# A language-model layer on eight cores: wide products at the head, P's mean on TensorE, and a reordered far end of the head

### Which function is being tuned?

```python
h = einsum('bse,me->bsm', E[x], P)            # E: 32000 x 128, P: 512 x 128
# indices run up to 127998; those past the table read its last row
def attn(x):                                  # x = layernorm(h), 16 heads of 32
    q, k, v, a, g = split(x @ w_in.T, 5)
    q = q * rsqrt(mean(q * q, per head) + eps)
    k = tanh(k); a = clip(sigmoid(a + 2.0), 0.6, 0.9995); u = k * v
    # per chunk of 64 tokens:
    prefix = cumprod(a_c); acc = cumsum(u_c / maximum(prefix, 1e-6))
    states = prefix * (state + acc); state = states[-1]
    y = sigmoid(g) * (q * memory) + (1 - sigmoid(g)) * v
    return y @ w_out.T
h = h + attn(layernorm(h))
def ffn(x):                                   # Wg, Wu: 4096 x 512, Wd: 512 x 4096, dequantized
    gate, up = x @ Wg.T, x @ Wu.T
    return (gelu_tanh(gate) * up) @ Wd.T
h = h + ffn(layernorm(h))
```

### What was edited?

The last row and the iota are multiplied with 128 rows instead of one: `last_row` becomes a tile of 128 partitions, zeroed by GpSimd, of which the DMA fills the first, and the identity compares iota times 128 with the sum. P's mean comes from four accumulated products of P's blocks, and VectorE's reduction is gone. Of the five products of zeros, two instead of four stand ahead of the iota, four instead of one behind it. The Gram matrix goes ahead of fold 0. At the far end of the head, `open_sum(0)` goes ahead of the last piece, and on VectorE the low scaling of the second matrix and the magnitudes go behind parts of the second tile's layer norm.

```diff
--- before.py
+++ after.py
@@ -58,7 +58,7 @@
 PT_BANK, GRAM_BANK, Q_BANK, MEAN_BANK, EMB_BANK = 0, 1, 0, 3, 4
 WARM_BANK, IOTA_BANK, LAST_BANK = 5, 6, 7
 X2_BANK, GATE_BANK = 2, 4
-WARM_FIRST, WARM_SECOND = 4, 1
+WARM_FIRST, WARM_SECOND = 2, 4
 Q_HEADS = D // HEAD_DIM
 
 
@@ -149,8 +149,7 @@
         iota = sb("iota", [P, P], F32)
         ones = sb("ones", [P, P], F32)
         mean = sb("mean", [P, P], F32)
-        p_sum = sb("p_sum", [P, P], F32)
-        last_row = sb("last_row", [1, P], F32)
+        last_row = sb("last_row", [P, P], F32)
         q_sum = sb("q_sum", [P, TT, Q_HEADS], F32)
         bias = sb("bias", [P, 4], F32)
         warm = sb("warm", [P, 4], F32)
@@ -171,8 +170,8 @@
         rstd = sb("rstd", [P, 2, TT], F32)
         ps = ctx.enter_context(nc.psum_tensor("ps", [P, 8, W], F32))
 
-        ids_in, last_in, p_in, scales_in, w_out_in = (
-            sem("ids_in"), sem("last_in"), sem("p_in"), sem("scales_in"), sem("w_out_in"))
+        last_zero, ids_in, last_in, p_in, scales_in, w_out_in = (
+            sem("last_zero"), sem("ids_in"), sem("last_in"), sem("p_in"), sem("scales_in"), sem("w_out_in"))
         emb_in = [sem(f"emb_in{t}") for t in range(TT)]
         w_in_in = [sem(f"w_in_in{j}") for j in range(N_PIECES)]
         packed_in = [sem(f"packed_in{s}") for s in range(PACKED_SLOTS)]
@@ -181,8 +180,8 @@
         zeros_ready, ones_ready, iota_turned, ident_ready, rows_ready = (
             sem("zeros_ready"), sem("ones_ready"), sem("iota_turned"), sem("ident_ready"), sem("rows_ready"))
         last_spread, last_copied, gathers_issued = sem("last_spread"), sem("last_copied"), sem("gathers_issued")
-        p_summed, p_turned, pt_copied, mean_made, pc_ready, gram_made, gram_copied = (
-            sem("p_summed"), sem("p_turned"), sem("pt_copied"), sem("mean_made"), sem("pc_ready"), sem("gram_made"),
+        p_turned, pt_copied, mean_made, pc_ready, gram_made, gram_copied = (
+            sem("p_turned"), sem("pt_copied"), sem("mean_made"), sem("pc_ready"), sem("gram_made"),
             sem("gram_copied"))
         pool_zero, pmax_ready, gmax_ready, s_up_ready, scales_scaled, parts_ready, undo_ready = (
             sem("pool_zero"), sem("pmax_ready"), sem("gmax_ready"), sem("s_up_ready"), sem("scales_scaled"),
@@ -266,6 +265,7 @@
                 nc.gpsimd.dma_start(scl[:, g % 2].rearrange("p s m w -> p (s m w)"), src)\
                     .then_inc(scl_in[g % 2], 16)
 
+            nc.gpsimd.memset(last_row[:, :], 0.0).then_inc(last_zero, 1)
             nc.gpsimd.memset(gmax[:, :], 0.0).then_inc(pool_zero, 1)
             pool.wait_ge(rows_ready, 1)
             pool.wait_ge(last_copied, 1)
@@ -406,7 +406,8 @@
                 nc.scalar.activation(sg[:, 0, :], piece(0, G), ACT.Sigmoid).then_inc(g_sig, 1)
 
             act.dma_start(ids_sb[:, :], ids).then_inc(ids_in, 16)
-            act.dma_start(last_row[:, :], table[VOCAB - 1:VOCAB, :]).then_inc(last_in, 16)
+            act.wait_ge(last_zero, 1)
+            act.dma_start(last_row[0:1, :], table[VOCAB - 1:VOCAB, :]).then_inc(last_in, 16)
             act.wait_ge(ones_ready, 1)
             nc.scalar.activation(warm[:, 0:1], bias[:, 0:1], ACT.Sqrt)
             copy_last_row()
@@ -475,13 +476,15 @@
 
             def spread_last_row():
                 pe.wait_ge(last_in, 16)
-                nc.tensor.matmul(ps[:, LAST_BANK, 0:P], ones[0:1, :], last_row[:, :], start=True, stop=True)\
+                nc.tensor.matmul(ps[:, LAST_BANK, 0:P], ones[:, :], last_row[:, :], start=True, stop=True)\
                     .then_inc(last_spread, 1)
 
             def make_mean():
-                pe.wait_ge(p_summed, 1)
-                nc.tensor.matmul(ps[:, MEAN_BANK, 0:P], mean[:, :], p_sum[:, :], start=True, stop=True)\
-                    .then_inc(mean_made, 1)
+                pe.wait_ge(p_in, 16)
+                for kt in range(KT):
+                    last = nc.tensor.matmul(ps[:, MEAN_BANK, 0:P], mean[:, :], p_sb[:, kt, :],
+                                            start=(kt == 0), stop=(kt == KT - 1))
+                last.then_inc(mean_made, 1)
 
             def turn_p():
                 pe.wait_ge(p_in, 16)
@@ -647,14 +650,14 @@
             pe.wait_ge(zeros_ready, 1)
             keep_warm(WARM_FIRST)
             pe.wait_ge(ones_ready, 1)
-            nc.tensor.matmul(ps[:, IOTA_BANK, 0:P], iota[0:1, :], ones[0:1, :], start=True, stop=True)\
+            nc.tensor.matmul(ps[:, IOTA_BANK, 0:P], iota[:, :], ones[:, :], start=True, stop=True)\
                 .then_inc(iota_turned, 1)
             keep_warm(WARM_SECOND)
             spread_last_row()
             make_mean()
             turn_p()
+            make_gram()
             fold(0)
-            make_gram()
             fold(1)
             fold(2)
             turn_emb(0)
@@ -681,9 +684,9 @@
             fold(8)
             fold(9)
             make_piece(8)
+            open_sum(0)
             make_last_piece(0)
             make_last_piece(1)
-            open_sum(0)
             project(0, 0)
             project(1, 0)
             open_sum(1)
@@ -939,12 +942,9 @@
 
             def make_identity():
                 dve.wait_ge(iota_turned, 1)
-                V_.tensor_tensor(ident[:, :], iota[:, :], ps[:, IOTA_BANK, 0:P], ALU.is_equal)\
+                V_.scalar_tensor_tensor(ident[:, :], iota[:, :], float(P), ps[:, IOTA_BANK, 0:P], ALU.mult,
+                                        ALU.is_equal)\
                     .then_inc(ident_ready, 1)
-
-            def sum_p():
-                dve.wait_ge(p_in, 16)
-                V_.tensor_reduce(p_sum[:, :], p_sb.rearrange("p k e -> p e k"), AX_X, ALU.add).then_inc(p_summed, 1)
 
             def center_p():
                 dve.wait_ge(mean_made, 1)
@@ -964,7 +964,6 @@
             at["iota"] = own.mark(V_.tensor_tensor_scan(iota[:, :], ones[:, :], ones[:, :], 0.0, ALU.mult, ALU.add))
             own.wait(at["iota"])
             V_.memset(mean[:, :], 1.0 / D).then_inc(ones_ready, 1)
-            sum_p()
             clamp_ids()
             make_identity()
             center_p()
@@ -1017,11 +1016,11 @@
             scale_high(0, 1)
             x2_low(0)
             shift_low(1)
-            scale_low(0, 1)
             second_stats(1)
             second_variance(1)
+            scale_low(0, 1)
+            second_norm(1)
             magnitudes(1)
-            second_norm(1)
             join_signs(1)
             scale_high(0, 2)
             x2_low(1)
```

### Where does the old version spend its time?

One profiled execution on the slowest core, in us unless ns is written; L12 is line 12 of the kernel. 1 busy time (PEld: TensorE's weight loads), 2 busy tenths in 40 slices (PEclk: granted clock), 3 DMA queues, 4 the chain that ended last, 5 costly groups with the idle time before them and its releaser, 6 DMA issues.

```text
span 180.8 us, 3168 instructions; the slowest of 8 cores (179.3 to 180.8 us)
## 1 busy us (share of the span) xinstructions
PE 173.2 (96%) x1339; PEld 138.1 (76%) x1339; DVE 135.1 (75%) x186; ACT 86.4 (48%) x105; POOL 7.7 (4%) x18
## 2 busy tenths in 40 slices
PE   7999999978979999999999999999999999999994
PEld 2687588863469987887878778787877878788762
DVE  3605979999999999999999979598597952702113
ACT  3023697378137837729719515745552573111200
POOL 0410000200000101001001001000100000000000
PEclk9999999999999999999999999999999999999999
DMA  7899999395002613804605402600700000000003
GB/s 126 269 290 287 311 341 319 85 198 108 0 4 87 145 33 91 174 0 126 138 13 153 99 0 53 125 0 2 160 17 0 0 4 0 0 4 0 0 0 116
DMA packets 4831, 17.53 MB, mean 97 GB/s; under 512 B 690, under 2 KB 977, under 8 KB 4690
## 3 DMA queue, kind: packets, MB, share of 16 engines
q1 hardware_dynamic: 3456, 11.01, 20.1%
q0 software_dynamic: 1216, 6.32, 16.8%
q10 hardware_dynamic: 146, 0.00, 0.0%
HBM read 10.62 MB, written 0.52 MB: 62 GB/s over the span
## 4 chain that ended last, share of the span: by engine, by line
PE 76%; DVE 13%; ACT 3%; DMA 3%; issue 2%; SPq 0%; DVEq 0%
PE ps L605 45%; PE ps L638 23%; PE ps L523 5%; DMA early<-w_in 3%; DVE region L865 1%; DVE w L751 1%; DVE w L756 1%; DVE parts_sb L780 1%; PE ps L531 1%; ACT w L304 1%; DVE late L912 1%; DVE region L860 1%; DVE region L871 1%; DVE stats L900 1%; DVE region L855 1%
## 5 line engine op out<-in xcount | busy, mean ns | idle before, releaser
L605 PE MATMUL ps<-x2T,w 128*128 128x256 f16 (+1 forms) x480 | 43.3, 251 | 0.0
L605 PE MATMUL ps<-x2T,early 128*128 128x256 f16 x384 | 43.2, 273 | 0.0
L605 PEld LDWEIGHTS ps<-x2T,w 128*128 128x128 f16 x480 | 39.0, 98 | 3.8 <-issue 0.6
L605 PEld LDWEIGHTS ps<-x2T,early 128*128 128x128 f16 x384 | 37.6, 98 | 4.3
L924 DVE SCALAR_TENSOR_TENSOR region<-region,undo,ps 128x512 f32<-128x512 f32 x16 | 11.9, 746 | 23.3 <-PE ps L605 23.1
L383 ACT ACTIVATE region<-region 128x512 f16<-128x512 f32 x16 | 10.1, 631 | 35.0 <-DVE region L924 35.0
L304 ACT ACTIVATE w<-codes 128x2048 f16<-128x2048 fp8e4 x12 | 22.7, 1898 | 0.4 <-DVE codes L736 0.4
L304 ACT ACTIVATE early<-codes 128x2048 f16<-128x2048 fp8e4 x12 | 22.7, 1895 | 0.0
L638 PE MATMUL ps<-w,region 128*128 128x256 f16 (+1 forms) x144 | 22.1, 308 | 0.0
L638 PE MATMUL ps<-early,region 128*128 128x256 f16 (+1 forms) x144 | 21.8, 308 | 0.0
L376 ACT ACTIVATE region<-ps,undo 128x512 f32<-128x512 f32 x16 | 10.9, 682 | 21.5 <-PE ps L605 21.5
(11 more groups left out here) (118 smaller groups left out, 124.9 us busy)
## 6 DMA issues: line engine op xcount, KB each, us to landing
scl<-parts_sb POOLq DMA_DIRECT2D x8, 768.0 KB, 5.7
early<-w_in SPq DMA_DIRECT2D x10, 512.0 KB, 9.5
packed_sb<-packed SPq DMA_DIRECT2D x8, 384.0 KB, 3.8
w_out_sb<-w_out SPq DMA_DIRECT2D x1, 1024.0 KB, 16.8
late<-all_scales SPq DMA_DIRECT2D x1, 768.0 KB, 8.9
early<-p_rows SPq DMA_DIRECT2D x1, 256.0 KB, 3.3
out<-late SPq DMA_DIRECT2D x1, 256.0 KB, 2.1
out<-late SPq DMA_DIRECT2D x2, 128.0 KB, 1.9
```

The costliest lines, as they stand in the source:

```text
L605: last = nc.tensor.matmul(ps[:, GATE_BANK + 2 * b + m, i * TOK + first:i * TOK + first + count], w[:, ws, m, 1 - kt // 2, at:at + P], x2T[ ...
```

### What were the times without the change?

| | before |
|---|---|
| time, median of 3 runs | 182.64 us (182.32 to 182.88) |
| the profiled execution's own time | 182.57 us |
| span of its slowest core | 180.8 us (all cores: 179.3 to 180.8) |
| TensorE busy | 173.2 us, 96% |
| VectorE busy | 135.1 us, 75% |
| ScalarE busy | 86.4 us, 48% |
| GpSimd busy | 7.7 us, 4% |
| chain that ended last | TensorE 76%, VectorE 13%, ScalarE 3%, DMA 3%, issue 2% |

### What was expected?

It took TensorE's order of work and the chain through it as the bound; 1.5 us at the head and 0.8 at the far end, 2.3 in all, less 0.2 for queue effects, gave 180.5 us, range 179.3 to 182.0.

### Faster or slower?

Slower: a run takes 12.8% more time than it did.

The changed kernel takes 205.85 us (median of 4 runs, 205.72 to 206.15) against 182.49 us (182.32 to 182.88, 4 runs): ratio 1.1276, 95% interval 1.1239 to 1.1312. The lower clock that this document is about is also seen now and then in the kernel before (in 3 of the 55 runs that stood beside the experiments), and the comparisons leave those out; in the new kernel it is in all 4.

The account below looks back on a forecast made before the run.

Parts of the forecast that it names:

- both gains: Head and far end of the head: 2.3 us in all, less 0.2 for queue effects, claimed to reach the end.
- The strongest way to a slower kernel: Head: clock rises no earlier, gathers and centred P about 1.3 us later, far end returns 0.8; 183.2 us; slower 0.05.
- the gain at the far end of the head: Low scaling removed from in front of the second statistics: 0.8 us saved up to the second tile's transposes at 54.35.
- The head's gain: Earlier clock makes fold 0 cost 1.9 instead of 3.75 us; embeddings' transposes begin 1.5 us earlier, 0.3 lost included.

### Why was the prediction wrong?

The prediction was 180.5 us, faster; measured were 205.85 us, slower, against 182.49 before.

**What set the time.** Pairs of cores, (0,1), (2,3), (4,5) or (6,7), lose clock. In the profiled run TensorE of two pairs is granted 0.81 of its clock, between its two levels of 1.2 and 2.4 GHz, from soon after 12 us to 175 us. The feed-forward part, bound by TensorE, does 420 products in 60 us there instead of 511. Those cores take 204 us, the others 179. The cause in the change is the wide warm-up: the iota and the last row multiplied with 128 rows, and two and four products of zeros in place of four and one. With it alone added to the kernel before, the time was 206.21 us, and a pair dropped in six of six runs; with all of the change but it, 182.77 us and none in four; both on one chip, on which the kernel before dropped in none of seven. Over the four kernels with this warm-up and real data (the new one; with the Gram matrix behind fold 0; with P's mean on VectorE; and the warm-up alone) 20 of 22 runs had a drop; the kernel before had one in 3 of 59.

How the warm-up brings the drop is shown in part. It lets TensorE reach its full rate earlier: P's transposes take 0.60 to 0.84 us in the eight cores of the new kernel, and 1.06 without the wide warm-up. What is then multiplied counts: with zeros as the weights of the first three folds, and nothing else changed, the time was 182.46 us, with no drop in ten runs. That was on a chip on which the new kernel itself did not run; the kernel before with the 128-row products alone dropped there in 5 of 11 runs.

That the time of the folds decides is only argued. With more zeros in front, the full-rate folds began at 9.0 to 10.0 us (183.83 us, no drop in twelve runs, but on a chip on which no dropping kernel was tried) and, with one-row products, at 9.7 to 11.3 us (184.51 us, a drop in one of four). In the new kernel they begin at 7.4 to 8.5 us. And early folds are not enough: with the Gram matrix behind fold 0, all eight cores of the profiled run began full-rate folds of real data at 6.4 to 7.4 us, and none fell (182.82 us). Nor does the fall always come with these folds: with P's mean left on VectorE, one pair was at 1.00 until 22 us and then at 0.81 until 182 us.

**The step that failed.** "After 54.4 us TensorE is full, so both gains reach the end." The time of that part was taken as fixed, from one trace at a granted clock of 1.00. The forecast took the clock as something that only rises with work, and asked only what is gained when it rises sooner. The strongest way to a slower kernel that it named (183.2 us) was that the clock would not rise sooner; that it would rise and then be taken back was not among the ways considered, and the range ended at 182.0. What the runs showed in its place is 0.81 of the clock for some 160 us in part of the cores, worth 23 us. The same step also fails where the clock stays up: the gain at the far end of the head did not reach the end, as told below.

The Trainium skill, "TensorE: Matmul & The Clock Gate", Part 1, tells of a peak-current limiter at 13/16 of the clock, which operands of zeros don't trip. The level agrees with the 0.81 here (13/16 = 0.8125), and no drop in ten runs with zeros as weights agrees as well. It says that the whole die is taken down once three of its cores are dense; here the measurement differs: pairs (0,1) and (6,7) dropped while their die's other cores kept 1.00, and before the change eight cores ran the same dense part at 1.00.

**What was right.** TensorE did reach its full rate sooner, during P's transposes or ahead of them instead of during fold 0: at the full rate three folds take 5.34 us, where in core 0 before the first alone took 3.75. In core 0 the embeddings' transposes came at 13.92 us instead of 15.58, 1.66 us where 1.5 were forecast. The agreement is in part luck: core 0 was the latest of eight before (13.77 to 15.58 us, median 14.5). The four cores that kept their clock after began at 12.58 to 13.63, median 13.4, so the gain is 1.1 us. At the far end TensorE's wait ahead of the second tile's transposes went from 1.20 to 0.36 us, 0.84 where 0.8 were forecast.

**The size, without the drop.** Even so the sum was too large: 2.3 us forecast (1.5 at the head, 0.8 at the far end), while cores that kept their clock took 179.0 us in the median against about 180.0 in the kernel before, 1 us.

The far end gives back what it gains. The VectorE work that was moved behind the statistics still stands ahead of its copy of the transposes, for which TensorE's next products wait. Core 3 before and after, from VectorE's unpacking of weights to that copy:

```profile
49.25 0.55 DVE L721 TENSOR_SCALAR packed_sb<-packed_sb 128x768 uint32<-128x768 uint32 x1
...
56.23 0.68 DVE L917 TENSOR_TENSOR x2T<-ps,x2T 128x512 f16<-128x512 f32 x1
```

```profile
48.07 0.55 DVE L724 TENSOR_SCALAR packed_sb<-packed_sb 128x768 uint32<-128x768 uint32 x1
...
55.21 0.68 DVE L920 TENSOR_TENSOR x2T<-ps,x2T 128x512 f16<-128x512 f32 x1
```

That is 6.98 us before and 7.14 after. TensorE now waits 0.62 us for this copy in each of the four cores that kept their clock, and in none before. From the second tile's transposes to its end a core took 126.5 us before and 127.2 after, so of the 0.84 us about 0.1 is left. The run with all of the change but the wide warm-up agrees: it has the waits of 0.36 and 0.62 us, and its cores took 180.15 us in the median, as did those of the kernel before beside it.

The head's gain is partly a new wait. VectorE unpacks weights ahead of the variance, and it waits for their load; in one core of the new kernel that kept its clock:

```profile
14.57 0.56 DVE L724 TENSOR_SCALAR packed_sb<-packed_sb 128x768 uint32<-128x768 uint32 x1 [7.07 <-DMA packed_sb<-packed]
15.16 0.96 DVE L732 TENSOR_SCALAR codes<-packed_sb 128x1536 uint32<-128x1536 uint32 x1
16.04 0.28 DVE L800 CUSTOM_DVE_ANT_0 z_emb<-ps,early 128x128 f32<-128x128 f32 x1
```

Its TensorE then shows

```profile
17.68 0.53 PE L516 MATMUL ps<-ident,early 128*128 128x128 f32 x2 [1.14 <-DVE early L814]
```

The product that the variance needs started at 14.13 us and takes 0.68, but the variance begins only at 16.04, behind the unpacking, and TensorE waits 1.14 us. Three of the four cores that kept their clock have such a wait (0.42 to 1.14 us); before the longest was 0.32. And the metric is the slowest of eight: where no core dropped (zero weights in three folds), the slowest core kept none of it that could be measured, 0.9993 (0.9959 to 1.0027).

### What carries over to other kernels?

A product that is made denser or earlier can cost clock for most of the rest of the run: after a change at the head, look at the granted clock of every core and of all runs before looking at the stage that was changed. The time of a program on eight cores is that of the unluckiest pair: with the wide warm-up alone 8 of 24 pairs dropped, and that put a drop into all six runs. Work of VectorE that is moved out from in front of one thing that TensorE waits for can turn up in front of the next: follow it to the next wait before counting the gain (0.84 us gained here, about 0.7 given back 4 us later). Zeros that let TensorE reach its full rate before the real data, and let the real data start a little later, cost 0.7% and 1.3% here (183.83 and 184.51 us), and 15 of 16 such runs had no drop. As no run set them against a dropping kernel on its chip often enough, that they avoid the loss of 23 us isn't shown; they were no gain over the kernel before.

### What did the runs show of the hardware that had not been expected?

- The lower grant is shared by pairs: (0,1), (2,3), (4,5), (6,7) drop together, in all cases but one with the same mean to 0.003. In the traces of the new kernel it holds 0.81 for some 160 us, also through feed-forward work that the same cores do at 1.00 when they were not caught, and goes back to 1.00 at 175 us with TensorE as busy as before. It can also begin later: in one pair of another kernel it held from 22 to 182 us.
- It depends on data: 10 of 16 pairs with real numbers in three folds, 0 of 40 with zeros as their weights, at the same times, though perhaps on different chips; on the chip with the zeros, the 128-row products alone gave 8 of 44.
- Products one row deep did not bring the full rate as early as 128-row ones did. In the kernel before, the transposes of P take 1.06 to 1.09 us in all eight cores; with only the two products made 128 rows deep, 0.63 in five of eight. More zeros do it as well: behind fourteen, with one-row products, 0.60.
- The clock column of the profile does not show the low rate at the start: it has 1.00 from 7.00 to 10.40 us in the kernel before, while fold 0 takes 3.75 us instead of 1.89.
- After an early rise, a pause can cost the clock again. In the kernel before with only the 128-row products, one core:

```profile
5.58 0.63 PE L492 MATMUL ps<-ident,early 128*128 128x128 f32 x4
8.21 3.25 PE L525 MATMUL ps<-early 128*128 128x256 f32 x8 [2.00 <-DMA early<-w_in]
```

The transposes ran at the full rate, and after 2.00 us of waiting for weights fold 0 runs mostly at the low one, here with 0.50 in the clock column from 9 to 12 us; the core took 181.3 us at a mean of 0.991.

What stays open: what decides whether a pair drops. Full-rate folds of real data from 7 to 8.5 us stand in each of the three traces of runs with a drop, but also in cores and in a run without one, and the kernel before, whose first fold runs mostly at the low rate, dropped in 3 of 59 runs. No run separated the time since the start from the time since the rise, and the kernels that move the folds ran on other chips than those that dropped in every run.
